# A gated scan layer whose gates are computed block by block inside the LSTM loop before it

## The chip, the core and the metric

The kernel runs on one core of one Trainium2 chip. TensorE (PE in the profile, with its weight loads shown apart as PEld), VectorE (DVE), ScalarE (ACT), GpSimd (POOL) and SyncE (SP, which only issues DMAs here) run their own instruction streams and meet at semaphores. The metric is the time of one execution in microseconds on the device, smaller is better.

## What is computed

`x` has 4 batch rows, 1024 time steps and 512 features. Four layers follow each other, each added to its input: a sparsifying mask, an LSTM, a gated scan, a second LSTM.

```python
x = x + mask_layer(x, cond)                 # |x| >= a sampled threshold
x = x + lstm(x, cond, Wx1, Wh1, b1)         # 1024 steps, h0 = cond
x = x + gated(x, cond, W_f, b_f, W_i, b_i, W_h, b_h)
x = x + lstm(x, cond, Wx3, Wh3, b3)

def gated(x, h0, ...):
    f, i = sigmoid(x @ W_f.T + b_f), sigmoid(x @ W_i.T + b_i)
    s = f + i + 1e-8
    f_norm, new_info = f / s, (i / s) * (x @ W_h.T + b_h)
    lc = cumsum(log(f_norm + 1e-8), axis=time)
    scaling = exp(lc[last] - lc_shifted_by_one)
    return cumsum(scaling * new_info, axis=time) + exp(lc) * h0
```

The gated layer needs its whole input before the last term `lc[last]` is known, but each column of `f_norm` and `new_info` needs only the same column of `x`.

## The kernel before, in words

Everything stays on the chip between the layers. `xa` and `xb` hold activations with features on the 128 partitions: 4 chunks (NC) of 128 features, and 4096 columns (1024 steps times 4 batch rows) in each. `scratch` holds weights and work buffers. Tensors of the first LSTM have the prefix `p_`, of the second `q_`, of the scan layer `g_`.

**The LSTMs.** `lstm` first prepares: bias rows, largest weights, weights split into two f16 parts (ACT writes the high parts, L479 and L487, DVE the low parts, L583 and L589), the first products with `x` (PE, L402). Then a hardware loop runs 128 rounds of 8 steps. A round has two halves, v = 0 and 1, of 4 steps, u = 0 to 3. A step is one chain: PE multiplies the last hidden state by the weights (`h_product`, L409), DVE transposes the sums (L597) and adds the parts (L602), ACT takes tanh and sigmoid (L497 to L508), DVE makes the new cell and hidden state (L605 to L623), and PE may start again. The units are dealt with in two halves, A and B, so that the engines overlap inside a step. While PE waits for the next hidden state it makes products of `x` for the next half round (`x_product`, L402, with `bias_product`, L397, at u = 0). POOL runs beside this: at each half round it splits the `x` of a later half into parts (`parts_of_x`, L355, L356, L359) and adds the hidden states that were made to `xa` (L389). ACT, DVE, PE and POOL each run their own copy of the loop; the order in each is the order of the code, and semaphores link them. The last of the preparation on SP is the load of the three gate weights, 1 MB each.

**The scan layer.** `gated_scan` transposes the gate weights (PE L727, DVE L771), then walks over 4 chunks times 8 blocks of 512 columns. For a block PE makes three products (L738), ACT two sigmoids and the logarithm (L750, L752, L754), DVE the sum, its reciprocal and three products (L780 to L790). Behind a chunk's blocks come its 4 batch rows: a log scan (DVE L797), two exponentials (ACT L759, L761), a product, a second scan and a sum (DVE L803, L805, L808), and POOL adds the layer's input (L718). The rows of chunk c lie between the blocks of chunk c+1; those of the last chunk lie alone at the end. Then the weights of the second LSTM are loaded.

**The end.** `store` transposes `xb` back and writes the output.

Of the kernel before, what the change touches and what calls it, by code (L numbers as in the profile page):

```python
# [21 lines left out]
P = 128  # L22
# [16 lines left out]
NF = NC // 2  # L39

# [38 lines left out]
def load_and_sparsify(nc, m, x, cond, lstm_loads):  # L79


    with ExitStack() as ctx:
        s = Sems(nc, ctx, "a_", "x0 x1 cond weights id0 tp cpv cps one absd recs recl expd thd zs cum le "
                                "hot gat gate2 msk upd recp")
# [19 lines left out]
        def _(sp):  # L104
# [10 lines left out]
            for dst, src in lstm_loads:  # L115
                load_weight(dst, src, sp, s["weights"])
            sp.wait_ge(s["weights"], 16 * len(RUNS) * NC * len(lstm_loads))

# [132 lines left out]
def lstm(nc, m, tag, x_all, weights, wh, b, wh_there, also_load=()):  # L251
# [7 lines left out]
    with ExitStack() as ctx:  # L259
        s = Sems(nc, ctx, tag, "bias biasd biasp exponent usual sxb xh xscaled xhi xw sq vmax root prep zero br0 ones amaxk amax amaxall cond dbl hi lo next "  # L260
                               "gates_a tr_a pre_a g_a pr_a c_a tc_a hi_a h_a "
                               "gates_b tr_b to_b pre_b preo_b g_b pr_b c_b tc_b hi_b h_b xadd "
                               + " ".join(f"wh{k}" for k in range(wh_there, NC)))
# [23 lines left out]
        class Half:  # L287


            def __init__(self, name, chunk):  # L290
# [15 lines left out]
                self.tanh_c = pst("TC" + name)[:, 0:M]  # L306
                self.sig_o = sbt("SIGO" + name, [P, M])

        first, second = Half("A", 0), Half("B", NF)
        assert first.o[1] == second.gif[0]  # L310
# [18 lines left out]
        def _(sp):  # L329
            for k in range(wh_there, NC):  # L330
                load_weight(stage, wh, sp, s[f"wh{k}"], [k])
# [12 lines left out]
            for dst, src in also_load:  # L344
                sp.dma_start(dst, src).then_inc(s["next"], 16)
            sp.wait_ge(s["biasp"], 16 * 3 * NJ)
            if also_load:
                sp.wait_ge(s["next"], 16 * len(also_load))

        @block.gpsimd  # L350
        def _(pool):
# [10 lines left out]
            nc.gpsimd.memset(ONES[:], 0.0).then_inc(s["ones"], 1)  # L362
            nc.gpsimd.memset(HH[:], 0.0).then_inc(s["xadd"], 2)
# [15 lines left out]
            with pool.Fori(0, ROUNDS) as r:  # L379
                for v in range(2):  # L380
# [8 lines left out]
                    nc.gpsimd.tensor_tensor(here, here, HH[:, v].rearrange("p u (c b) -> p c u b", b=B), ALU.add).then_inc(s["xadd"], 1)  # L389

        @block.tensor
        def _(pe):
# [25 lines left out]

            pe.wait_ge(s["biasp"], 16 * 3 * NJ)
# [19 lines left out]
            with pe.Fori(0, ROUNDS) as r:  # L439
                for v in range(2):  # L440
                    for u in range(V):
# [19 lines left out]
                        if u == V - 1:  # L461
                            last.then_inc(s["xw"], 1)

        @block.scalar
        def _(act):
# [24 lines left out]

            def steps(scale, half_scale):
                nc.scalar.activation(one_sig[:], m.eps[:], ACT.Sigmoid)
                with act.Fori(0, ROUNDS) as r:
# [429 lines left out]
```

## Time and profile before

| | us |
|---|---|
| median of 3 runs (7898.89 to 7899.87) | 7899.61 |
| the profiled execution | 7896.71 |
| its span in the trace | 7894.5 |
| loop of the first LSTM, 245.5 to 3785.5 | 3540.0 |
| scan layer, 3785.5 to 4265.9 | 480.4 |
| preparation of the second LSTM, to 4325.8 | 59.9 |
| loop of the second LSTM, to 7867.0 | 3541.2 |

In the page of the profile, PE is busy 68% of the span, DVE 70%, ACT 29%, POOL 11%; the two loops make up nine tenths of it. The mean granted TensorE clock is 0.976 of full speed: full (2.4 GHz) in both loops, partly at half (1.2 GHz) in the stages between. One should read such a profile stage by stage. In a loop of dependent steps the time is the length of the chain through the engines, so an engine's busy share tells little; in the scan layer it is a question of which engine's work does not fit beside the others'.

### The profile page before, as it was taken

How to read it: one execution, taken by the hardware profiler on the slowest of the kernel's cores; microseconds unless marked ns; L12 is line 12 of the kernel's file. 1: busy time of each engine (PE TensorE's matmuls, PEld its weight loads, DVE VectorE, ACT ScalarE, POOL GpSimd, SP SyncE). 2: the span in 40 equal slices, each digit the busy share in tenths (PEclk: the TensorE clock that was granted, in tenths of full speed). 3: DMA queues.
4: the chain of work that ended last, by engine and by line, in shares of the span. 5: the costliest groups of instructions: out<-in, count | busy, mean ns of one | idle time of the engine just before them, and what ended most of it. 6: DMA issues, size and time to landing. Idle time of an engine off the chain costs nothing. (4 is left out here: it accounts for less than half of the span.)

```text
span 7894.5 us, 402402 instructions
## 1 busy us (share of the span) xinstructions
PE 5371.6 (68%) x169280; PEld 4152.5 (53%) x169280; DVE 5546.4 (70%) x35379; ACT 2263.5 (29%) x12741; POOL 843.5 (11%) x2143
## 2 busy tenths in 40 slices
PE   1577777666777777666983776667777776667776
PEld 0455555555555555555431555555555555555555
DVE  7766777776666677776678777776666777766666
ACT  4322222222222222222354222222222222222222
POOL 5100000000000000000013000000000000000000
PEclk5899999999999999999996999999999999999999
DMA  2000000000000000000001000000000000000001
GB/s 85 17 0 0 0 0 0 0 0 0 0 0 0 0 0 0 0 0 0 0 0 43 0 0 0 0 0 0 0 0 0 0 0 0 0 0 0 0 0 43
DMA packets 32261, 37.24 MB, mean 5 GB/s; under 512 B 6112, under 2 KB 22496, under 8 KB 32224
## 3 DMA queue, kind: packets, MB, share of 16 engines
q1 hardware_dynamic: 32224, 36.76, 1.4%
q8 instruction: 21, 0.34, 0.0%
q14 instruction: 16, 0.13, 0.0%
HBM read 28.34 MB, written 8.39 MB: 5 GB/s over the span
## 5 line engine op out<-in xcount | busy, mean ns | idle before, releaser
L409 PE MATMUL q_PA<-scratch,q_H 128*8 128x256 f16 (+1 forms) x32768 | 1258.3, 274 | 1058.9 <-DVE q_H L623 1058.9
L409 PE MATMUL p_PA<-scratch,p_H 128*8 128x256 f16 (+1 forms) x32768 | 1257.5, 274 | 1059.0 <-DVE p_H L623 1059.0
L409 PEld LDWEIGHTS q_PA<-scratch,q_H 128*8 128x8 f16 (+1 forms) x32768 | 647.8, 90 | 1487.4 <-DVE q_H L623 1346.8
L409 PEld LDWEIGHTS p_PA<-scratch,p_H 128*8 128x8 f16 (+1 forms) x32768 | 647.3, 90 | 1487.4 <-DVE p_H L623 1346.8
L409 PE MATMUL q_PB<-scratch,q_H 128*8 128x256 f16 (+1 forms) x32768 | 1250.1, 273 | 0.0
L409 PE MATMUL p_PB<-scratch,p_H 128*8 128x256 f16 (+1 forms) x32768 | 1249.6, 273 | 0.0
L597 DVE STREAM_TRANSPOSE q_GT<-q_PA 128x192 f32<-128x192 f32 (+1 forms) x2048 | 526.3, 295 | 744.7 <-PE q_PA L409 744.7
L597 DVE STREAM_TRANSPOSE p_GT<-p_PA 128x192 f32<-128x192 f32 (+1 forms) x2048 | 526.3, 295 | 743.8 <-PE p_PA L409 743.8
L409 PEld LDWEIGHTS q_PB<-scratch,q_H 128*8 128x8 f16 (+1 forms) x32768 | 834.7, 92 | 59.9
L409 PEld LDWEIGHTS p_PB<-scratch,p_H 128*8 128x8 f16 (+1 forms) x32768 | 834.1, 92 | 60.2
L497 ACT ACTIVATE q_GBA<-q_PREA 128x24 f32<-128x24 f32 x1024 | 194.8, 190 | 1898.0 <-DVE q_PREA L602 1898.0
L497 ACT ACTIVATE p_GBA<-p_PREA 128x24 f32<-128x24 f32 x1024 | 195.0, 190 | 1896.6 <-DVE p_PREA L602 1896.6
L597 DVE STREAM_TRANSPOSE q_GT<-q_PB 128x192 f32<-128x192 f32 (+1 forms) x2048 | 639.5, 312 | 0.0
L597 DVE STREAM_TRANSPOSE p_GT<-p_PB 128x192 f32<-128x192 f32 (+1 forms) x2048 | 639.4, 312 | 0.0
L389 POOL TENSOR_TENSOR xb<-xb,q_HH 128x64 f32 x256 | 81.9, 320 | 3164.3 <-DVE q_H L623 3164.3
L389 POOL TENSOR_TENSOR xa<-xa,p_HH 128x64 f32 x256 | 81.7, 319 | 3163.7 <-DVE p_H L623 3163.7
L602 DVE TENSOR_TENSOR q_PREA<-q_GT 128x24 f32<-128x24 f32 (+1 forms) x2048 | 368.2, 180 | 34.9
L602 DVE TENSOR_TENSOR p_PREA<-p_GT 128x24 f32<-128x24 f32 (+1 forms) x2048 | 368.0, 180 | 34.9
L738 PE MATMUL g_z<-xa,scratch 128*128 128x512 f32 x768 | 352.2, 620 | 48.2 <-DVE scratch L790 45.6
L623 DVE SCALAR_TENSOR_TENSOR q_H<-q_HH,q_H 128x8 f16<-128x8 f32 x2048 | 342.1, 167 | 35.5
L623 DVE SCALAR_TENSOR_TENSOR p_H<-p_HH,p_H 128x8 f16<-128x8 f32 x2048 | 341.9, 167 | 35.4
L615 DVE TENSOR_TENSOR p_HH<-p_SIGOB,p_TCB 128x8 f32<-128x8 f32 x1024 | 166.2, 162 | 251.9 <-ACT p_TCB L508 251.9
(220 smaller groups left out, 9260.0 us busy)
## 6 DMA issues: line engine op xcount, KB each, us to landing
scratch<-in_x_dram SPq DMA_DIRECT2D x8, 1024.0 KB, 5.4
out_dram<-xa SPq DMA_DIRECT2D x16, 512.0 KB, 6.0
xb<-in_L_cond_Wx_dram SPq DMA_DIRECT2D x8, 384.0 KB, 6.4
xb<-in_L_cond_Wh_dram SPq DMA_DIRECT2D x8, 384.0 KB, 6.2
xa<-in_L_cond_Wx_dram SPq DMA_DIRECT2D x8, 384.0 KB, 5.9
xa<-in_L_cond_Wh_dram SPq DMA_DIRECT2D x8, 384.0 KB, 6.0
xb<-in_L_cond_Wx_dram SPq DMA_DIRECT2D x8, 128.0 KB, 6.7
xb<-in_L_cond_Wh_dram SPq DMA_DIRECT2D x8, 128.0 KB, 6.5
```

The source lines that it names most:

```text
L389: nc.gpsimd.tensor_tensor(here, here, HH[:, v].rearrange("p u (c b) -> p c u b", b=B), ALU.add).then_inc(s["xadd"], 1)
L409: last = nc.tensor.matmul(half.banks[buf][Q * j:Q * j + rows, 0:GA * Q], H[:, u, k, 0:rows], w16[:, part, k, j, half_cols(half)], start=False,
L497: nc.scalar.activation(first.tanhs, first.pre_gif.rearrange("p (n m) -> p n m", n=3), ACT.Tanh, scale=half_scale).then_inc(s["g_a"], 1)
L597: return nc.vector.transpose(GT[:, lo:hi, :].rearrange("p g n -> p (g n)"), half.banks[v][:, (lo - half.at) * Q:(hi - half.at) * Q])
L602: return nc.vector.tensor_tensor(by_unit(dst), GT[:, lo:hi, at:at + B], GT[:, lo:hi, at + B:at + 2 * B], ALU.add)
L615: return nc.vector.tensor_tensor(HH[:, v, u, half.cols], half.sig_o[:], half.tanh_c, ALU.mult)
L623: return nc.vector.scalar_tensor_tensor(nxt[:, :, B:2 * B], by_unit(HH[:, v, u, half.cols]), H_SCALE, nxt[:, :, 0:B], ALU.mult, ALU.subtract)
L738: last = nc.tensor.matmul(banks[w * 2 + n % 2][:], wt[:, w, k, c * P:(c + 1) * P], m.xa[:, k, blk * TBB:(blk + 1) * TBB], start=(k == 0), ...
```

## The change

The gates of the scan layer, down to `f_norm` and `new_info`, are no longer made in `gated_scan` for all columns. They are made in the loop of the first LSTM, one piece of 128 features by 128 columns in each round from the fifth on (124 pieces: 31 blocks of 128 columns times 4 chunks; a block of columns is finished by 4 rounds and worked on in the next 4). The 32nd block is left for `gated_scan`. In numbers per such round:

- POOL copies the gate weights of the round's chunk, 128 x 1536 values, from `scratch` to a fixed place in `xb` at the start of the round, since the place of the weights changes with the round.
- PE makes the three gate products of 4 matmuls each, 128 x 128 by 128 x 128, in f32 into a bank `Z`: after the `x` products of steps (v, u) = (0, 2), (0, 3) and (1, 0).
- ACT makes sigmoid, sigmoid and the biased copy, 128 columns each, after step (1, 0).
- POOL adds the two gates, adds 1e-8, multiplies by the reciprocal and by the candidate: five operations on 128 x 128.
- DVE makes the reciprocal in two halves of 64 columns, at the start of steps (1, 2) and (1, 3).
- SP stores the 128 KB to a tensor `kept` in device memory.

Before the loop the gate weights are loaded at the start of SP's list and not at its end, transposed by PE into eight banks and copied back by ACT (12 copies of 128 x 512). The loop is written twice: 4 rounds without this work, then two nested loops of 31 and 4. Both halves' `tanh_c` now share a bank, in both LSTMs. In `gated_scan` the 2 MB pieces of `kept` are loaded, the last block is computed, the logarithm runs over whole chunks of 4096 columns, and the scans are as they were, with no blocks between them. Its weights loads for the second LSTM start earlier. The biases' loads move to the first stage.

The core of the diff:

```diff
+AHEAD = V
+AB = P
+LATE = T * B // AB - 1
+RPB = AB // UB
+EARLY = LATE - 2
+GATES_AT = ((0, 2), (0, 3), (1, 0))
...
+        def all_rounds(eng, a_round):
+            if not front:
+                with eng.Fori(0, ROUNDS) as r:
+                    a_round(r)
+                return
+            with eng.Fori(0, AHEAD) as r:
+                a_round(r)
+            with eng.Fori(1, ROUNDS // RPB) as block:
+                with eng.Fori(0, RPB) as c:
+                    a_round(eng.snap(block * RPB + c), c, block)
...
+                for n in range(AHEAD, ROUNDS):
+
+                    sp.wait_ge(s["ninfo"], n - AHEAD + 1)
+                    sp.dma_start(front.stored(n % RPB, n // RPB - 1), NORM[:]).then_inc(s["stored"], 16)
+                    if n == ROUNDS - 2:
+                        sp.wait_ge(s["stored"], 16 * (1 + RPB * EARLY))
+                        for c in range(1):
+                            sp.dma_start(front.ratios(c, 0, EARLY), front.stored_ratios(c, 0, EARLY)).then_inc(s["next"], 16)
+                sp.wait_ge(s["stored"], 16 * (1 + ROUNDS - AHEAD))
...
+                if c is not None:
+                    nc.gpsimd.tensor_copy(front.chunk, front.wt_chunk(c)).then_inc(s["chunk"], 1)
...
+                    if c is not None and v == 0:
+                        front_n = pool.snap(r - (AHEAD - 1))
+                        pool.wait_ge(s["fic"], front_n)
+                        nc.gpsimd.tensor_tensor(GS[:], FIC[:, 0], FIC[:, 1], ALU.add).then_inc(s["fi1"], 1)
+                        pool.wait_ge(s["fi1"], front_n)
+                        nc.gpsimd.tensor_tensor(GS[:], GS[:], EPS[:], ALU.add).then_inc(s["gsum"], 1)
+                        pool.wait_ge(s["rec"], front_n)
+                        nc.gpsimd.tensor_tensor(FIC[:, 1], FIC[:, 1], GS[:], ALU.mult).then_inc(s["inorm"], 1)
+                        pool.wait_ge(s["stored"], pool.snap(r * 16 - 16 * (AHEAD - 1)))
+                        nc.gpsimd.tensor_tensor(NORM[:, 0], FIC[:, 0], GS[:], ALU.mult)
+                        pool.wait_ge(s["inorm"], front_n)
+                        nc.gpsimd.tensor_tensor(NORM[:, 1], FIC[:, 2], FIC[:, 1], ALU.mult).then_inc(s["ninfo"], 1)
+
...
+            def turn(n):
+                w, k = divmod(n, NC)
+                if n >= len(turned):
+                    pe.wait_ge(s["cw"], n - len(turned) + 1)
+                for h in range(NC):
+                    last = nc.tensor.transpose(turned[n % len(turned)][:, h * P:(h + 1) * P],
+                                               front.natural[:, w * NC + h, k * P:(k + 1) * P], m.ident[:])
+                last.then_inc(s["tw"], 1)
...
+                        if c is not None and (v, u) in GATES_AT:
+                            w = GATES_AT.index((v, u))
+                            if w == 0:
+                                pe.wait_ge(s["xadd"], pe.snap(r * 2 + 2))
+                                pe.wait_ge(s["chunk"], pe.snap(r - (AHEAD - 1)))
+                            for k in range(NC):
+                                last = nc.tensor.matmul(Z[:, w * AB:(w + 1) * AB], front.chunk[:, w * NC + k, :],
+                                                        xt[:, k, bass.ds(block * AB - AB, AB)], start=(k == 0), stop=(k == NC - 1))
+                            if w == 2:
+                                last.then_inc(s["z"], 1)
...
+                for n in range(3 * NC):
+                    w, k = divmod(n, NC)
+                    act.wait_ge(s["tw"], NC * (w + 1))
+                    nc.scalar.activation(front.wt[:, w, k, :], turned[n % len(turned)][:], ACT.Copy).then_inc(s["cw"], 1)
...
+                        if c is not None and u == V:
+                            act.wait_ge(s["z"], act.snap(r - (AHEAD - 1)))
+                            for w, f in enumerate((ACT.Sigmoid, ACT.Sigmoid, ACT.Identity)):
+                                last = nc.scalar.activation(FIC[:, w], Z[:, w * AB:(w + 1) * AB], f, bias=m.bias2[:, w, bass.ds(c, 1)])
+                            last.then_inc(s["fic"], 1)
...
+                        if c is not None and v == 1 and u >= 2:
+                            if u == 2:
+                                dve.wait_ge(s["gsum"], dve.snap(r - (AHEAD - 1)))
+                            part = GS[:, (u - 2) * AB // 2:(u - 1) * AB // 2]
+                            last = nc.vector.reciprocal(part, part)
+                            if u == 3:
+                                last.then_inc(s["rec"], 1)
...
+            def logarithm(c):
+                if c == 0:
+                    act.wait_ge(s["fn"], 1)
+                act.wait_ge(s[f"r{c}"], 16)
+                nc.scalar.activation(lr(c), lr(c), ACT.Ln, bias=m.eps[:]).then_inc(s["ln"], 1)
...
+            for c in range(NC):
+                done = EARLY if c == 0 else 0
+                sp.dma_start(front.ratios(c, done, LATE), front.stored_ratios(c, done, LATE)).then_inc(s[f"r{c}"], 16)
+                if c < 2:
+                    sp.dma_start(ni_buf[c][:, 0:LATE * AB], front.stored_infos(c)).then_inc(s[f"n{c % 2}"], 16)
+            for c in range(2, NC):
+                sp.wait_ge(s["sn"], (c - 1) * B)
+                sp.wait_ge(s["hid"], (c - 1) * B)
+                sp.dma_start(ni_buf[c % 2][:, 0:LATE * AB], front.stored_infos(c)).then_inc(s[f"n{c % 2}"], 16)
+            sp.wait_ge(s["z"], 3)
+            sp.wait_ge(s["out"], NF * B)
+            load_weight(weights[0], wx, sp, s["next"])
             sp.wait_ge(s["out"], (NC - 1) * B)
-            load_weight(weights[0], wx, sp, s["next"])
```

POOL in a round of the first LSTM's loop (L379 before, L350 after). Before:

```order
L379 ISA
L383 REGISTER_ALU
L355 ISA
L355 TENSOR_TENSOR p_XC<-xa,p_SXB 128x64
L356 TENSOR_TENSOR p_XH<-xa,p_SXB 128x16x4
L357 REGISTER_ALU
L359 TENSOR_TENSOR p_XH<-p_XC,p_XH 128x16x4
L386 ISA
L389 ISA
L389 TENSOR_TENSOR xa<-xa,p_HH 128x4x16
L355 ISA
L355 TENSOR_TENSOR p_XC<-xa,p_SXB 128x64
```

After, from the start of the round, and then from the addition to `xa` of the first half on:

```order
L426 COPY xb<-scratch 128x1536
L429 ISA
L430 REGISTER_ALU
L395 ISA
L395 TENSOR_TENSOR p_XC<-xa,p_SXB 128x64
```

```order
L436 TENSOR_TENSOR xa<-xa,p_HH 128x4x16
L439 REGISTER_ALU
L440 TENSOR_TENSOR p_GS<-p_FIC 128x128
L442 TENSOR_TENSOR p_GS<-p_GS,p_EPS 128x128
L444 TENSOR_TENSOR p_FIC<-p_FIC,p_GS 128x128
L445 ISA
L446 TENSOR_TENSOR p_NORM<-p_FIC,p_GS 128x128
L448 TENSOR_TENSOR p_NORM<-p_FIC 128x128
L395 ISA
L395 TENSOR_TENSOR p_XC<-xa,p_SXB 128x64
```

A copy stands ahead of the split of `x` for the first half, and five operations stand between the addition and the split for the second half.

PE in step (0, 3) and the start of the next one, before (`p_PA` and `p_PB` are the banks of the two halves):

```order
L409 MATMUL p_PA<-scratch,p_H 32x256 x16
L409 MATMUL p_PB<-scratch,p_H 32x256 x12
L409 MATMUL p_PA<-scratch,p_H 32x256 x16
L409 MATMUL p_PB<-scratch,p_H 32x256 x20
L402 MATMUL p_PB<-xb,p_XH 32x256 x16
L443 REGISTER_ALU
L409 MATMUL p_PA<-scratch,p_H 8x256 x16
```

After:

```order
L470 MATMUL p_PA<-scratch,p_H 32x256 x16
L470 MATMUL p_PB<-scratch,p_H 32x256 x12
L470 MATMUL p_PA<-scratch,p_H 32x256 x16
L470 MATMUL p_PB<-scratch,p_H 32x256 x20
L463 MATMUL p_PB<-xb,p_XH 32x256 x16
L547 MATMUL p_Z<-xa,xb 128x128 x4
L521 REGISTER_ALU
L470 MATMUL p_PA<-scratch,p_H 8x256 x16
```

Four gate matmuls stand behind the `x` products, where PE waited for the next hidden state.

DVE at step (1, 2), before and after:

```order
L618 SCALAR_TENSOR_TENSOR p_H<-p_SIGOB,p_TCB 128x2x4
L623 SCALAR_TENSOR_TENSOR p_H<-p_HH,p_H 128x2x4
L632 REGISTER_ALU
L597 STREAM_TRANSPOSE p_GT<-p_PA 128x192
L597 STREAM_TRANSPOSE p_GT<-p_PA 128x64
```

```order
L726 SCALAR_TENSOR_TENSOR p_H<-p_HH,p_H 128x2x4
L737 REGISTER_ALU
L739 RECIPROCAL p_GS<-p_GS 128x64
L742 REGISTER_ALU
L700 STREAM_TRANSPOSE p_GT<-p_PA 128x192
L700 STREAM_TRANSPOSE p_GT<-p_PA 128x64
```

Half of the reciprocal stands ahead of the transposition that waits for PE.

## Rows read from the trace of the kernel before

**Rows 1.** Busy time by stage: PE, PEld, DVE, ACT, POOL, clock, DMA share, GB/s

```profile
245.50:3785.50 3540.00, 2478.68 (x83979) 1974.59 (x83968) 2476.40 (x17408) 938.10 (x6144) 311.65 (x1024) 1.00 0.00 0
3785.50:4265.90 480.40, 357.64 (x816) 155.98 (x816) 356.32 (x237) 213.10 (x204) 72.49 (x18) 0.88 0.04 13
```

**Rows 2.** Order of time, steps' starts: start us, us, engine, line, out<-in, [idle before]

```profile
2011.43 0.34 PEld L409 LDWEIGHTS p_PA<-scratch,p_H 128*32 128x32 f16 x16 [1.36 <-DVE p_H L623]
...
2014.88 0.32 PEld L409 LDWEIGHTS p_PA<-scratch,p_H 128*8 128x8 f16 x16 [1.36 <-DVE p_H L623]
...
2016.31 0.52 DVE L597 STREAM_TRANSPOSE p_GT<-p_PA 128x192 f32<-128x192 f32 x2 [0.72 <-PE p_PA L409]
...
2018.43 0.22 PEld L409 LDWEIGHTS p_PA<-scratch,p_H 128*16 128x16 f16 x12 [1.26 <-DVE p_H L623]
```

**Rows 3.** The same view, last rows of the scan layer

```profile
4226.46 4.03 POOL L718 TENSOR_TENSOR xb<-xb,xa 128x1024 f32<-128x1024 f32 x1 [8.52 <-DVE xb L808]
4226.49 6.15 DVE L797 TENSOR_TENSOR_SCAN g_LC<-one,xb 128x1024 f32<-128x1024 f32 x1
...
4232.56 1.97 DVE L803 TENSOR_TENSOR scratch<-scratch,xb 128x1024 f32<-128x1024 f32 x1
...
4245.11 1.97 DVE L803 TENSOR_TENSOR scratch<-scratch,xb 128x1024 f32<-128x1024 f32 x1
...
4251.39 2.02 DVE L803 TENSOR_TENSOR scratch<-scratch,xb 128x1024 f32<-128x1024 f32 x1
...
4261.60 4.03 POOL L718 TENSOR_TENSOR xb<-xb,xa 128x1024 f32<-128x1024 f32 x1 [4.30 <-DVE xb L808]
```

**Rows 4.** The same view, L602 in two steps, POOL beside the second

```profile
2013.31 0.17 DVE L602 TENSOR_TENSOR p_PREA<-p_GT 128x24 f32<-128x24 f32 x1
...
2016.36 0.32 POOL L355 TENSOR_TENSOR p_XC<-xa,p_SXB 128x64 f32<-128x64 f32 x1 [0.20 <-issue]
...
2016.64 0.32 POOL L356 TENSOR_TENSOR p_XH<-xa,p_SXB 128x64 f16<-128x64 f32 x1
2016.74 0.27 DVE L602 TENSOR_TENSOR p_PREA<-p_GT 128x24 f32<-128x24 f32 x1
```

**Rows 5.** The same view, consecutive weight loads of the scan layer's gate products

```profile
3807.00 0.19 PEld L738 LDWEIGHTS g_z<-xa,scratch 128*128 128x128 f32 x1 [0.24 <-issue]
3807.43 0.19 PEld L738 LDWEIGHTS g_z<-xa,scratch 128*128 128x128 f32 x1 [0.24 <-issue]
```

**Rows 6.** Groups by line and shape: count | busy us, mean ns | idle before

```profile
L782 DVE RECIPROCAL g_GS<-g_GS 128x512 f32<-128x512 f32 x32 | 107.3, 3353 | 1.1
...
L759 ACT ACTIVATE xb<-g_LC 128x1024 f32<-128x1024 f32 x16 | 34.1, 2131 | 48.1 <-DVE g_LC L797 48.1
...
L754 ACT ACTIVATE xb<-g_F,eps 128x512 f32<-128x512 f32 x32 | 23.1, 722 | 167.3 <-DVE g_F L784 167.3
...
L761 ACT ACTIVATE g_LC<-g_LC 128x1024 f32<-128x1024 f32 x16 | 16.9, 1058 | 0.5
L759 ACT ACT_TABLE_LOAD x13 | 16.7, 1283 | 0.2
```

**Rows 7.** DMA issues of the page: KB each, us from issue to landing

```profile
scratch<-in_L_cond_W_h_dram SPq DMA_DIRECT2D x1, 1024.0 KB, 10.3
```

**Rows 8.** Order of time, end of the first LSTM's preparation

```profile
229.13 9.90 ACT L487 ACTIVATE xb<-xb,p_sc 128x512 f16<-128x512 f32 x16 [2.60 <-PE p_PB L429]
...
245.55 0.62 PE L409 MATMUL p_PA<-scratch,p_H 128*8 128x256 f16 x16
```

**Rows 9.** Groups of POOL's instructions over the whole span

```profile
L134 POOL TENSOR_TENSOR scratch<-mk 128x1024 f32<-128x1024 f32 x16 | 44.8, 2799 | 76.6 <-DVE mk L219 76.6
...
L371 POOL TENSOR_SCALAR xa<-xa 128x512 f32<-128x512 f32 x4 | 6.0, 1488 | 2.8 <-DVE q_amaxk L527 2.8
L361 POOL MEMSET p_BR<- 128x2048 bf16 x1 | 1.8, 1804 | 0.3 <-POOLq L82 0.3
```

**Rows 10.** The page's costliest groups, ACT's first tanh of a step

```profile
L497 ACT ACTIVATE p_GBA<-p_PREA 128x24 f32<-128x24 f32 x1024 | 195.0, 190 | 1896.6 <-DVE p_PREA L602 1896.6
```

More of the change, by code:

```diff
@@ L116, in _ @@
                 load_weight(dst, src, sp, s["weights"])
+            with nc.allow_non_contiguous_dma(reason="small vectors, features to partitions"):
+                for dst, src in small:
+                    sp.dma_start(dst, src).then_inc(s["small"], 16)
             sp.wait_ge(s["weights"], 16 * len(RUNS) * NC * len(lstm_loads))
+            sp.wait_ge(s["small"], 16 * len(small))
         @block.gpsimd
@@ L329, in _ @@
         def _(sp):
+            if front:
+                for dst, src in front.loads:
+                    sp.dma_start(dst, src).then_inc(s["next"], 16)
             for k in range(wh_there, NC):
@@ L417, in _ @@
             in_between, rest = of_first[:BETWEEN], of_first[BETWEEN:]
+            def turn(n):
[6 more added lines that the diff above has]
+                last.then_inc(s["tw"], 1)
+            if front:
+                pe.wait_ge(s["next"], 16 * len(front.loads))
+                for n in range(len(turned)):
+                    turn(n)
             pe.wait_ge(s["biasp"], 16 * 3 * NJ)
@@ L438, in _, with a_round @@
             last.then_inc(s["xw"], 1)
-            with pe.Fori(0, ROUNDS) as r:
+            if front:
+                for n in range(len(turned), 3 * NC):
+                    turn(n)
+                pe.wait_ge(s["cw"], 3 * NC)
+            def a_round(r, c=None, block=None):
                 for v in range(2):
@@ L667, in gated_scan @@
+def gated_scan(nc, m, front, pad, weights, wx, wh, ahead):
     with ExitStack() as ctx:
-        s = Sems(nc, ctx, "g_", "next tw cw z f i gs rg fn inm ni ln one lc ex0 ex1 sn hid sum out small")
+        s = Sems(nc, ctx, "g_", "next z f cand gs rg fn inm ni tail ln one lc ex0 ex1 sn hid sum out "
+                                + " ".join(f"r{c}" for c in range(NC)) + " n0 n1")
         sbt = lambda n, shape, dt=F32: ctx.enter_context(nc.sbuf_tensor("g_" + n, shape, dt))
-        banks = [ctx.enter_context(nc.psum_tensor(f"g_z{i}", [P, 512], F32)) for i in range(8)]
@@ L679, in gated_scan @@
-        items = [(c, n) for c in range(NC) for n in range(TB)]
+        ni_buf = [m.scratch[:, i * XCOLS:(i + 1) * XCOLS] for i in range(2)]
         block = ctx.enter_context(nc.Block())
@@ L721, in _ @@
         def _(pe):
[L722 to L736 removed]
+            for w in range(3):
+                for c in range(NC):
@@ L761, in exponentials @@
                 nc.scalar.activation(lc[:, 1:T + 1], lc[:, 1:T + 1], ACT.Exp).then_inc(s["ex1"], 1)
-            blocks_and_scans(gates, exponentials, lambda c, b, q: None)
+            logarithm(0)
+            for c in range(NC):
+                if c + 1 < NC:
+                    logarithm(c + 1)
+                for b in range(B):
+                    exponentials(c, b, c * B + b)
         @block.vector
```

183 lines of the change are left out of this document (86 added, 97 removed).

## The prediction

> **What bounds the kernel now.** I read the stages first, then the order of time inside a round, then the groups. The busy times by stage [rows 1] show a loop in which PE and DVE are each busy 2480 of 3540 us: no engine is full, the chain of 1024 steps is the time. One step is 3.44 to 3.55 us; in it PE sits idle 1.26 to 1.36 us and DVE 0.72 us before the next work comes [rows 2]. That idle time is what the change wants to use. The scan layer takes 480.4 us with PE busy 358 and DVE 356 of it [rows 1]: two nearly full engines, then a tail of four rows alone.
>
> The second thing to see is how DVE and POOL meet. In the tail, a log scan on DVE starts 0.03 us after POOL's addition and takes 6.15 us, while the addition takes 4.03 [rows 3]: the scan did nothing until the addition was over. The same is there in the loop on a small scale: L602 starts at 2016.74 while L356 runs from 2016.64 to 2016.96, is recorded with 0.27 us where it has 0.17 in other steps, and the following step comes 3.55 us after the one before and not 3.44 [rows 2, 4]. So a POOL operation that reads SBUF stops a DVE operation with two inputs from SBUF. This decides the case, since the change puts six operations of POOL into each round.
>
> **What the scan layer gives back.** After the change it has no blocks. Its start: the last block's 48 matmuls are 96 records of 128 columns. A record of 512 columns comes every 0.43 us [rows 5], so 128 columns need at least 0.107; a weight load takes 0.19 in the same rows. I take 0.15: 64 records until the second gate are 9.6 us (6.9 to 12.2). Then the second gate's four sigmoids of 128 columns: 512 columns take 0.72 and 1024 take 1.06 [rows 6], and 24 take 0.19 [rows 10], so 128 take about 0.3, together 1.2. DVE's sum, reciprocal (3.35 [rows 6]) and product make 4.9. The logarithm over 4096 columns at about 0.7 ns a column is 3.2; a second one, the exponential's table (1.28) and the first exponential (2.13 [rows 6]) are 6.6 more, and 0.8 passes at the stage's beginning: the first hidden scan starts at about 26 us. The loads do not bind: 4.3 MB are wanted by then, and the three 1 MB loads of gate weights, sent within 1.7 us of each other, have all landed after 10.3 us [rows 7].
>
> From there the tail's rhythm holds for all 16 rows: 12.55 us from one product L803 to the next with a log scan and POOL's addition between, 6.28 without [rows 3]. 14 x 12.55 + 6.3 = 182.0, and from the last L803 to the end of the last addition 4265.6 - 4251.4 = 14.2. The layer is then 26 + 182 + 14 = 222 us (216 to 232) where it was 480: **-258 us**. The 4.03 us of POOL's addition stand inside each 12.55; who adds up DVE's own work alone promises 60 us too much.
>
> **What the preparation costs.** ACT is free at 239.0; PE ends the products of `x` and starts the loop at 245.55 [rows 8]. ACT's first four copies fit in between. The other eight wait for transpositions that stand behind those products: 1 us until the eighth, then 8 x 0.7 = 5.6, an operation of 512 columns each [rows 6]. **+7 us** (5 to 10). The three gate-weight loads now stand ahead of the bias's, which DVE wants only after its reductions, some 18 us into the stage: hidden. The stores of the loop find idle queues (DMA share 0.00 [rows 1]); SP's wait for `ninfo` has only stores behind it. The last store ends with the last addition, 0 to 1 us. The preparation of the second LSTM keeps its 60 us.
>
> **What a round of the loop costs, 124 times.**
>
> - POOL's copy. No row shows a copy on POOL. Bounds: writing alone, 1804 ns for 2048 elements, is 0.88 ns each, so 1536 take 1.45 us with the start; one input with arithmetic, 1488 ns for 512, is 2.9 each, 4.4 us [rows 9]. A copy has no arithmetic, so I take the lower, 1.45. It starts where L355 did, 1.48 us after the step's first weight load (2016.36 - 2014.88), and L602 wants its inputs at 1.86 [rows 2, 4]. The copy's record would end at 2.93. In [rows 4] L602 lost 0.10 while the record overlapped 0.22, so the lock is free 0.12 before a record's end: 2.93 - 0.12 - 1.86 = 0.95 us lost on the chain. The three small operations behind it now fall into the busy part of DVE, 0.1 each, less the 0.10 already paid: 0.15. Together **1.1** (0.95 to 4.1).
> - POOL's five operations of 128 columns: 64 columns take 0.32 [rows 4] and the slope is at most 2.6 ns (L134, 2799 for 1024 [rows 9]), so 0.45 each. The sums come when ACT has finished, about 1.1 us into step (1, 1), and end near 2.0: almost clear. The multiplications begin after the second half of the reciprocal, 1.3 us into step (1, 3): the first is clear, the second holds L602 until 2.1, the third and the split behind it cost 0.1 each. **0.4** (0 to 2.0).
> - DVE's reciprocals: 3353 ns for 512 is 6.3 ns a column [rows 6], 64 take about 0.5, in an idle of 0.72 [rows 2]: hidden, **0**. If the sum came late the whole step would stand, which I price in the range.
> - ACT's three operations, 0.9 us, in an idle of 1.85 before the next tanh (1896.6 by 1024 [rows 10]): **0**.
> - PE's gate products: 8 records between 0.107 and 0.19 are 0.9 to 1.5 us, into an idle of 1.36 in two places and about 1.15 in the third (the bias products stand there). **0.2** (0 to 1.0).
>
> Sum 1.7 us a round, 211 us. In all: 7896.7 - 258 + 7 + 211 = 7857 for an execution like the profiled one; the median stood 3 us above it, so **7860 us**, 0.5% faster. A measurement of this kernel tells 0.2%, 16 us, from no change. The point where it turns is (258 - 7) / 124 = 2.02 us a round: the forecast is only 0.3 us a round away from it, and this is the honest state of the matter.
>
> The Trainium skill, "SBUF — State Buffer", section "SBUF: two separate sides", has the rule that speaks against this change: the port pair that DVE and GpSimd share is an exclusive lock, held for the whole instruction, taken by GpSimd operations and by DVE ones with two SBUF inputs. The trace agrees at 6.15 us for the scan. By the same skill, "GPSIMD Engine Reference", section 3.1 (Elementwise — side-by-side cycle accounting), a GpSimd body of at most two operations an element is bound at 1.03 cycles of 1.2 GHz; worked out from it, a copy of 1536 would be 1.3 us, and the sum 19 us lower, as an estimate. No run shows that yet.
>
> **The rivals.**
>
> - Slower: the copy runs as the arithmetic of one input does. 4.4 us, 4.0 us of them on the chain, put a round at 4.6 us: 7860 + 124 x 2.9 = 8220. It decides from a copy of 1.8 us on. For it: L371 is the only one-input row of POOL that reads; against it: a copy computes nothing. Half way, at 2.4 us, gives 7975.
> - Slower, by PE: weight loads of full f32 tiles can't hide behind 128 columns (0.19 against 0.107), the hidden state finds PE busy, 1.0 a round: 7960. For it, the load's 0.19 in every row; against it, loads do hide behind 512 columns, spaced by 0.43.
> - Faster by much: the copy, with one input, doesn't stop DVE, or falls before L602. Then a round costs 0.6 and the time is 7725. Nothing shown excludes it: every stop seen is by an addition or multiplication of two inputs.
> - Nothing is lost in the loop at all: 7650. It needs both lock and PE to be harmless, and [rows 4] speak against it.
>
> **How the numbers follow.** Forecast, 7800 to 7884 : 0.37. Large gain, under 7800: 0.12. PE or a copy somewhat longer, 7884 to 8090: 0.33. The slow copy, above 8090: 0.18. The range leaves out most of the last and the deepest gains: 7710 to 8090. Faster by over 0.2% takes all of the first but a little, and the second: 0.48; same 0.10; slower 0.42. The likeliest case alone is 7800 to 7884.
>
> **What would show it.** The scan layer near 222 us and its rows 12.55 us apart; if it isn't, the first term is wrong. In the loop of the first LSTM, rounds of 27.66 + 1.7 us: the copy's duration in POOL's rows, L705 (the former L602) in the first step recorded with about 1.1 us instead of 0.17, the idle before the transposition of steps (1, 2) and (1, 3) filled by the reciprocal, and PE's idle before the hidden products near 0.1 where gates were placed. The first four rounds, without gates, should be as before. The prediction is wrong if the copy has another duration than 1.45, if L705 doesn't wait for it, or if the three steps with gate products are longer than the others by more than 0.1 us. Only the first LSTM may change: the second's 3541 us should stand, or the shared bank costs something.

## Result, and the profile after

The changed kernel takes 7878.4 us (median), the kernel before 7898.9; the ratio is 0.9973, with an interval of 0.9963 to 0.9984. The forecast was 7860, the range 7710 to 8090. So the kernel is 0.27% faster: the scan layer gives 256 us, the loop of the first LSTM takes 231 back, the preparation 5.

| | before | after |
|---|---|---|
| median | 7898.9 | 7878.4 |
| preparation of the first LSTM | 245.5 | 250.6 |
| its loop | 3540.0 | 3771.0 |
| scan layer | 480.4 | 224.3 |

Busy time by stage of the kernel after, to be held against [rows 1]; the columns are start and end, length, PE, PEld, DVE, ACT, POOL, the clock, the DMA share and GB/s:

```profile
0.00:250.60 250.60, 40.54 (x312) 33.94 (x313) 180.52 (x236) 130.25 (x176) 121.56 (x60) 0.58 0.25 80
250.60:4021.60 3771.00, 2896.91 (x86944) 2358.23 (x86944) 2785.43 (x17656) 1065.61 (x6518) 760.53 (x1768) 0.99 0.02 5
4021.60:4245.90 224.30, 12.58 (x96) 12.42 (x96) 201.01 (x74) 76.67 (x54) 66.33 (x18) 0.53 0.25 92
```

PE took 418 us of work into its loop, POOL 449. The loop is 231.0 us longer, 1.86 us for each of the 124 rounds that carry gates. The turn was forecast at 2.02.

Where these 1.86 us are shows, for the most part, in one round in order of time (start us, us, engine, line, out<-in, idle before). Of the first step here are the transposition, POOL's operations and the first three VectorE operations behind them, which answer to [rows 2, 4]. It is the first of the four rounds of a block:

```profile
2014.54 0.32 POOL L436 TENSOR_TENSOR xa<-xa,p_HH 128x64 f32 x1 [1.38 <-DVE p_H L726]
2015.11 0.52 DVE L700 STREAM_TRANSPOSE p_GT<-p_PA 128x192 f32<-128x192 f32 x2 [0.82 <-PE p_PA L470]
2015.15 1.46 POOL L426 COPY xb<-scratch 128x1536 f32 x1 [0.29 <-issue]
2015.55 1.11 DVE L705 TENSOR_TENSOR p_PREA<-p_GT 128x24 f32<-128x24 f32 x1
...
2016.57 0.37 DVE L700 STREAM_TRANSPOSE p_GT<-p_PB 128x192 f32<-128x192 f32 x1
2016.57 0.32 POOL L395 TENSOR_TENSOR p_XC<-xa,p_SXB 128x64 f32<-128x64 f32 x1
...
2016.91 0.28 DVE L708 SCALAR_TENSOR_TENSOR p_PRA<-p_GBA 128x16 f32<-128x16 f32 x1
```

L705, 0.17 us in an undisturbed step, is recorded with 1.11: it stands until POOL's copy is over, and behind it the second transposition (one PSUM input, 0.37 as ever) waits in DVE's queue. Held for 0.94 us (1.11 less 0.17), that is until 2016.49, it is let go 0.12 before the copy's record ends at 2016.61.

Not every round is like this one. L705 stands 1.06 to 1.12 us in the 31 rounds that start a block, and 0.95 to 0.96 in the 93 others, where POOL starts the copy without the 0.29 us of issue and so earlier after the step's first product (1.32 us instead of 1.58). The next round:

```profile
2044.44 1.46 POOL L426 COPY xb<-scratch 128x1536 f32 x1
2044.99 0.96 DVE L705 TENSOR_TENSOR p_PREA<-p_GT 128x24 f32<-128x24 f32 x1
```

The second place is the round's last step, where three of the five new POOL operations run straight into the three small ones of before:

```profile
2040.39 0.46 POOL L444 TENSOR_TENSOR p_FIC<-p_FIC,p_GS 128x128 f32<-128x128 f32 x1 [6.14 <-DVE p_GS L739]
2040.81 0.46 POOL L446 TENSOR_TENSOR p_NORM<-p_FIC,p_GS 128x128 f32<-128x128 f32 x1
2041.02 0.30 DVE L705 TENSOR_TENSOR p_PREA<-p_GT 128x24 f32<-128x24 f32 x1
2041.22 0.46 POOL L448 TENSOR_TENSOR p_NORM<-p_FIC 128x128 f32<-128x128 f32 x1
...
2041.66 0.35 DVE L705 TENSOR_TENSOR p_PREB<-p_GT 128x32 f32<-128x32 f32 x1
...
2041.92 0.33 DVE L711 SCALAR_TENSOR_TENSOR p_GBA<-p_PRA 128x8 f32<-128x8 f32 x1
...
2042.45 0.28 DVE L705 TENSOR_TENSOR p_PREA<-p_GT 128x8 f32<-128x8 f32 x1
```

Each of the four DVE operations has 0.17 to 0.20 in undisturbed steps, and is held 0.10 to 0.16 here: 0.54 us.

The third place is in the step behind the copy. In 16 of the 31 rounds that start a block TensorE's granted clock falls to its half level (1.2 GHz) as step (0, 1) begins, and stays there for most of it. Before it fell, PE had sat idle 1.62 us before the hidden products of step (0, 0) and 2.01 before those of step (0, 1), since the copy held L705. The first products of one such step, and a stretch behind them (columns as in the table by stage):

```profile
2135.58 0.93 PE L470 MATMUL p_PA<-scratch,p_H 128*16 128x256 f16 x16 [2.01 <-DVE p_H L726]
```

```profile
2136.00:2139.00 3.00, 3.00 (x64) 2.16 (x58) 0.87 (x6) 0.19 (x1) 0.00 (x0) 0.50 0.00 0
```

The same 16 matmuls take 0.61 us at the full clock. The 16 steps are 17.9 us too long together, 0.14 a round. The other 15 such rounds have the same idle time and no fall, and no row shows what sets them apart; the 93 others, with 1.75 us of idle time there, have no fall, nor has the loop before.

Taken over rounds 9 to 128 of the traces, from PE's first hidden product of a step to that of the next, a round is:

| step | before | after | longer | what stands there |
|---|---|---|---|---|
| (0, 0) | 3.55 | 4.39 | 0.84 | the copy holds L705 |
| (0, 1) | 3.44 | 3.59 | 0.15 | TensorE at half clock in 16 rounds |
| (1, 0) | 3.44 | 3.60 | 0.16 | PE's products, see experiment 5 |
| (1, 1) | 3.44 | 3.60 | 0.16 | the sum L442 holds L705 for 0.17 |
| (1, 3) | 3.45 | 3.99 | 0.54 | the four operations above |

The other three steps stayed within 0.01. That is 1.85 of the 1.86.

DVE's reciprocals, on the other hand, cost nothing: 0.55 us in the idle time before a transposition, which is only shorter for it:

```profile
2036.33 0.55 DVE L739 RECIPROCAL p_GS<-p_GS 128x64 f32<-128x64 f32 x1
...
2037.13 0.51 DVE L700 STREAM_TRANSPOSE p_GT<-p_PA 128x192 f32<-128x192 f32 x2 [0.24 <-PE p_PA L470]
```

In the scan layer the rows have the rhythm of [rows 3]: 12.53 to 12.80 us from one product L914 to the next, the longest where a chunk begins and a small copy stands between, as here. Two products L914 and what is between them:

```profile
4086.25 1.97 DVE L914 TENSOR_TENSOR scratch<-scratch,xb 128x1024 f32<-128x1024 f32 x1
...
4092.70 4.03 POOL L843 TENSOR_TENSOR xb<-xb,xa 128x1024 f32<-128x1024 f32 x1 [8.51 <-DVE xb L919]
4092.72 6.14 DVE L903 TENSOR_TENSOR_SCAN g_LC<-one,xb 128x1024 f32<-128x1024 f32 x1
4098.79 0.20 DVE L910 COPY scratch<-g_FIC 128x128 f32<-128x128 f32 x1
...
4099.02 2.01 DVE L914 TENSOR_TENSOR scratch<-scratch,xb 128x1024 f32<-128x1024 f32 x1
```

The second LSTM's loop did not move (3537.7 us from its first hidden product to its last, 3537.8 before); its PREA additions take 180 ns on the mean, those of the first LSTM 248 (both shapes together), in the profile's groups:

```profile
L705 DVE TENSOR_TENSOR p_PREA<-p_GT 128x24 f32<-128x24 f32 (+1 forms) x2048 | 507.8, 248 | 35.0
...
L705 DVE TENSOR_TENSOR q_PREA<-q_GT 128x24 f32<-128x24 f32 (+1 forms) x2048 | 367.9, 180 | 34.9
```

That one pair of rows holds 140 of the 231 us.

### The profile page after: what moved, and what is told of

It reads as the page before. It is cut to its first block and busy times, and to the rows that moved or that the text cites. A ratio compares the mean times of both kernels' runs of the same rounds, so it can differ in the third digit from the quotient of the medians.

```text
span 7874.4 us, 410188 instructions
## 1 busy us (share of the span) xinstructions
PE 5453.9 (69%) x171584; PEld 4399.5 (56%) x171584; DVE 5701.7 (72%) x35464; ACT 2262.2 (29%) x12975; POOL 1286.5 (16%) x2888
## 5 line engine op out<-in xcount | busy, mean ns | idle before, releaser
L705 DVE TENSOR_TENSOR p_PREA<-p_GT 128x24 f32<-128x24 f32 (+1 forms) x2048 | 507.8, 248 | 35.0
L547 PE MATMUL p_Z<-xa,xb 128*128 x2976 | 430.9, 288 | 0.0
L547 PEld LDWEIGHTS p_Z<-xa,xb 128*128 128x128 f32 x2976 | 360.0, 191 | 78.6 <-issue 78.6
L705 DVE TENSOR_TENSOR q_PREA<-q_GT 128x24 f32<-128x24 f32 (+1 forms) x2048 | 367.9, 180 | 34.9
```

The costliest lines, as they stand in the source:

```text
L547: last = nc.tensor.matmul(Z[:, w * AB:(w + 1) * AB], front.chunk[:, w * NC + k, :], xt[:, k, bass.ds(block * AB - AB, AB)], start=(k == 0) ...
L705: return nc.vector.tensor_tensor(by_unit(dst), GT[:, lo:hi, at:at + B], GT[:, lo:hi, at + B:at + 2 * B], ALU.add)
```

## Experiments

The theory: the loop's loss is DVE held by POOL's operations that read SBUF. The rivals: the added work itself is too much for the chain (PE's products, or the wait for the copied weights); any copy through SBUF costs this; the nested loops and their waits cost it. Experiments 1, 2 and 6 and the first run of experiment 3 are one execution each; the others are four, which lay within 2.6 to 6.9 us of each other.

**1. One part made small at a time.** Lines of the three edits:

```
tiny_copy    nc.gpsimd.tensor_copy(front.chunk[:, 0:1, :], front.wt_chunk(c)[:, 0:1, :])
tiny_five    the five GpSimd operations on [:, 0:1] of FIC, GS, EPS and NORM
short_gates  for k in range(1):   instead of   for k in range(NC):
```

> The changed kernel, but POOL copies only the first 128 of the 1536 columns of the gate weights in a round; PE multiplies by whatever stands in the rest, so the gates are not the real ones. Theory (the lock): in the changed kernel's trace the first step of a round is 0.95 us longer than the same step before, because L705 waits 0.94 us for the 1.46 us copy. A copy of about 0.2 us ends before L705 wants its inputs, so a round loses 0.95 us less: 124 x 0.95 = 118 us, about 7758 us. Rival (the written-twice, nested loop and the extra instructions cost the time, the wait is only where it shows): less than 20 us gained, 7856 or more.

Measured 7755.4 us: 123 under the changed kernel, 0.99 us a round. The trace divides it: 0.83 in step (0, 0), and 0.15 in step (0, 1), since without the hold TensorE's clock never falls in the loop. The 0.95 of the expectation was read from the one round above; the mean is lower, and the clock makes up for it.

> The changed kernel, but POOL's five operations on the gates run on 1 column and not on 128, so the stored gates are not the real ones; order, waits and all else stand. Theory: steps (1, 1) and (1, 3) are 0.14 and 0.54 us longer because these operations and the split behind them hold DVE's two-input operations. With operations of 0.1 us nearly all of it goes, but the split of x stays in its new place: 0.5 to 0.65 a round, 62 to 80 us, 7796 to 7815 us. Rival (ACT's and PE's extra work makes those steps longer): under 10 us gained.

Measured 7804.7: 74 less, 0.59 a round. It is all in the two steps of the five operations: 0.16 in (1, 1), which is then as long as before the change, and 0.42 in (1, 3), where 0.12 stays, since the split of `x` still stands there. The copy's step is as long as in the changed kernel (4.39 on the mean). What an operation on POOL costs is not its length but how far it reaches into DVE's two-input work.

> The changed kernel, but PE makes one matmul and not four for each gate, so the gates are not the real ones. Theory: only step (1, 0), where the bias products stand too, is longer for PE's sake, by 0.15 us: 124 x 0.15 = 19 us, 7858 us. Rival (the gate products also delay the other steps by address updates and full-width weight loads): 50 us or more.

Measured 7850.3: 28 less, 0.23 a round. Not all of it is PE's time: step (1, 0) is 0.16 shorter and step (1, 1) 0.04 longer, and in step (0, 1) 0.10 is gone, because TensorE's clock fell in 10 rounds here and not in 16. The products themselves cost some 0.12 to 0.16; the matmuls aren't the loss, but they aren't free.

**2. All added work made small at once** (the three edits together; reciprocals and activations on one column, gate products of one column):

> The added work is cut to almost nothing with its waits kept: the copy, the five GpSimd operations, both reciprocals and the three activations work on one column, each gate has one matmul of one column instead of four of 128 (the gates are not computed). What is left is the loops' own cost: the loop of rounds is now two nested loops with the first four rounds apart, and the small instructions' issue and waits. The sum over the steps of one round left 0.08 us unexplained. Theory: 0 to 0.15 us a round is left, 7648 to 7670. Rival: the nested loops or the waits cost a good part of the loss: above 7700.

Measured 7649.7: 229 less, 1.84 a round. The rival of the loops falls: nested loops and waits cost 3 us at most. From its loop's first hidden product at 251.95 to the scan layer's first product at 3795.98 are 3544 us; in the changed kernel the loop's end is 1.0 before that product, so the loop took 3543 here, against 3540 before the change. The three single edits give 0.99 + 0.59 + 0.23 = 1.81, so nearly all the loss is theirs (of the clock's part, some is counted in the first and again in the third).

**3. The copy with all its values, placed elsewhere.** On POOL in three pieces, the second and third behind `h_b` of the next two steps:

```
-  nc.gpsimd.tensor_copy(front.chunk, front.wt_chunk(c)).then_inc(s["chunk"], 1)
+  nc.gpsimd.tensor_copy(front.chunk[:, 0:NC, :], front.wt_chunk(c)[:, 0:NC, :])
...
+  for w in range(1, 3):
+      pool.wait_ge(s["h_b"], pool.snap(r * U + (w + 1)))
+      last = nc.gpsimd.tensor_copy(<the w-th NC tiles>)
...
```

> The changed kernel with POOL's copy cut in three pieces of 512 columns: the first where the copy was, the second and third each after the hidden state of the next two steps, where DVE has no two-input operation for 1.1 us. All values are the real ones. Theory (it is where the lock falls that costs, not how much POOL does): a piece of 0.5 us from 1.48 us on holds L705 for at most 0.1 us, the others nothing: 0.85 to 0.95 a round, 105 to 118 us, 7758 to 7771 us. Rival (POOL's total work in a round counts): nothing gained, 7876 us or, with more instructions, above.

Measured 7755.4, the same as with hardly any copy. Order of time, POOL's pieces and the DVE operations that the whole copy used to hold:

```profile
2017.58 0.61 POOL L426 COPY xb<-scratch 128x512 f32 x1
2018.13 0.17 DVE L710 TENSOR_TENSOR p_PREA<-p_GT 128x24 f32<-128x24 f32 x1
...
2020.63 0.61 POOL L435 COPY xb<-scratch 128x512 f32 x1 [1.40 <-DVE p_H L731]
...
2021.62 0.17 DVE L710 TENSOR_TENSOR p_PREA<-p_GT 128x24 f32<-128x24 f32 x1
```

The first piece ends as L710 starts, the second 0.38 before it. Same engine, same bytes, no loss: it is the overlap that costs. TensorE's clock does not fall in this loop either. Then the same copy on ScalarE:

```
+  if c is not None and u < 3:
+      nc.scalar.activation(front.chunk[:, u * NC:(u + 1) * NC, :],
+                           front.wt_chunk(c)[:, u * NC:(u + 1) * NC, :], ACT.Copy)
```

> ScalarE makes the copy of the weights, as three pieces of 512 columns in the first three steps of a round, each issued after the step's last tanh; everything else is as in the changed kernel. If the 0.95 to 1.0 us that VectorE waits at the start of a round is due to GpSimd making the copy (both sides of the two-input VectorE instructions in SBUF held off), ScalarE's copy costs nothing of it: about 7757, as the copy cut into pieces gave 7755.4. If any engine's copy of 128x1536 f32 costs that time, for SBUF's bandwidth or for the weights' wait on TensorE, it stays near 7878. If ScalarE's pieces of about 0.6 us delay its next activations, up to 3 x 0.3 us a round come back: 7757 to 7868.

Measured 7764.8 (ratio to before 0.9831, 0.9814 to 0.9847). ScalarE's copy holds nobody, so "any copy through SBUF" falls. It is 9 us behind split_copy. There POOL's three small operations came behind the first piece; here, without it, they start earlier, and L395 and L396 hold L710, by 0.18; the 9 us are 0.08 a round:

```profile
2022.28 0.32 POOL L395 TENSOR_TENSOR p_XC<-xa,p_SXB 128x64 f32<-128x64 f32 x1 [0.29 <-issue]
2022.56 0.32 POOL L396 TENSOR_TENSOR p_XH<-xa,p_SXB 128x64 f16<-128x64 f32 x1
2022.59 0.35 DVE L710 TENSOR_TENSOR p_PREA<-p_GT 128x24 f32<-128x24 f32 x1
```

**4. No POOL in the added work.** As act_copy, ScalarE's three operations one step earlier, and (the last lines in words):

```
-GATES_AT = ((0, 2), (0, 3), (1, 0))
+GATES_AT = ((0, 1), (0, 2), (0, 3))
...
-  (GpSimd: two additions, three products)
+  if u == 1:   GS = (FIC[:, 0] + 1e-8) + FIC[:, 1];  reciprocal(GS[:, 0:48])        on VectorE
+  elif u == 2: reciprocal(GS[:, 48:])
+  else:        the three products
```

> As act_copy, and the gates' sum, both reciprocals and the three products all on VectorE, in its idle time at the start of the last three steps of a round (sum and reciprocal of 48 columns, reciprocal of 80 columns, three products); the gates' matmuls one step earlier; GpSimd keeps only what it did before the change. If the loop's loss of 1.86 us a round is the hold of VectorE by GpSimd (0.95 copy, 0.68 five operations) plus 0.15 of TensorE, and VectorE's 0.72 us of idle time hides what is put there, 0.15 to 0.3 us a round is left: 7655 to 7690. If VectorE has no room for them, they cost their own durations, some 1.5 us a round, against the 0.68 saved: 7840 to 7870.

Measured 7653.9 us (ratio to before 0.9691, 0.9675 to 0.9707): 4 us above the kernel that computes next to nothing of the gates. The last step of the round, in order of time:

```profile
2050.81 0.62 PE L458 MATMUL p_PA<-scratch,p_H 128*32 128x256 f16 x16 [1.07 <-DVE p_H L719]
2051.44 0.28 DVE L740 TENSOR_TENSOR p_FIC<-p_FIC,p_GS 128x128 f32<-128x128 f32 x1
2051.64 0.28 DVE L742 TENSOR_TENSOR p_NORM<-p_FIC,p_GS 128x128 f32<-128x128 f32 x1
2051.85 0.29 DVE L744 TENSOR_TENSOR p_NORM<-p_FIC 128x128 f32<-128x128 f32 x1
...
2052.69 0.17 DVE L698 TENSOR_TENSOR p_PREA<-p_GT 128x24 f32<-128x24 f32 x1
...
2054.26 0.61 PE L458 MATMUL p_PA<-scratch,p_H 128*8 128x256 f16 x16 [1.08 <-DVE p_H L719]
```

Three products in 0.70 us of DVE's idle time, and 3.45 us from step to step. On POOL they took 1.3 us and, with the three small operations behind them, held four others. What is left against the old loop stands mostly in the step after these, where POOL's small operations hold L698 for 0.18 us; before the change they held it for 0.10 [rows 4]. That step is 0.09 longer than before. The rival, that DVE has no room, falls.

**5. The gates' place alone.** The changed kernel, and of experiment 4 only the line `GATES_AT`:

> As the changed kernel, but the three gates' matmuls stand behind steps 2, 3 and 4 of a round instead of steps 3, 4 and 5. TensorE waits 1.07 to 1.08 us for h before a plain step and only 0.86 before the step behind one that starts a half round, where it also makes eight bias products; a gate's products take 1.16. Theory: the gate behind step 5 is the one that shows (the step behind it was 3.60 instead of 3.45), and moving it takes back 0.15 us a round, 18 us: 7855 to 7865. Rival: each gate costs the same wherever it stands, and the time stays at 7878.

Measured 7854.4, 0.9955 of before in the same comparison (0.9938 to 0.9971); the changed kernel was at 0.9973. By these ratios 15 us less, 0.12 a round; the intervals overlap, so the size leans on the trace. There step (1, 0) takes 3.43 instead of 3.60 and step (1, 1) 0.04 more, a gain of 0.13 (the fall of the clock is still there, in 11 rounds that cost 17 us). The trace shows PE with the idle time of 1.07 before the hidden products of a plain step, and no idle time where products of 1.16 us stand:

```profile
2015.12 1.16 PE L547 MATMUL p_Z<-xa,xb 128*128 x8
...
2018.56 1.16 PE L547 MATMUL p_Z<-xa,xb 128*128 x8
...
2023.13 0.61 PE L470 MATMUL p_PA<-scratch,p_H 128*16 128x256 f16 x16 [0.85 <-DVE p_H L726]
2026.77 0.62 PE L470 MATMUL p_PA<-scratch,p_H 128*24 128x256 f16 x16 [1.28 <-DVE p_H L726]
2030.21 0.62 PE L470 MATMUL p_PA<-scratch,p_H 128*32 128x256 f16 x16 [1.07 <-DVE p_H L726]
```

The 0.85 is behind a step that starts a half round and also makes eight bias products; there 1.16 us do not fit, in the others almost.

**6. The scan layer's lock.** The constant that both scans read is put in PSUM:

```
+unit = ctx.enter_context(nc.psum_tensor("g_unit", [P, 512], F32))
-running = m.one[:].broadcast_to([P, T])
+running = unit[:, 0:1].broadcast_to([P, T])
```

> In the scan layer the constant one that both scans read as their first input lies in PSUM instead of SBUF; nothing else is changed. If GpSimd's addition holds off VectorE instructions because these have two inputs in SBUF, the logarithm's scan (6.15 us beside the addition of 4.03) now runs in about 2.1 beside it, and the multiply behind it waits for the addition's last 1.9 us: rows of 10.6 instead of 12.55, the time 30 us lower, 7845 to 7850. If the scan is held off whatever its inputs are, rows stay at 12.55 and the time at 7878. If a scan that reads PSUM is slower, each of the 32 scans costs that too.

Measured 7841.9, 36 us less:

```profile
4085.70 4.04 POOL L844 TENSOR_TENSOR xb<-xb,xa 128x1024 f32<-128x1024 f32 x1 [6.34 <-DVE xb L921]
4085.72 2.29 DVE L905 TENSOR_TENSOR_SCAN g_LC<-g_unit,xb 128x1024 f32<-128x1024 f32 x1
4087.93 1.89 DVE L912 COPY scratch<-g_FIC 128x128 f32<-128x128 f32 x1
...
4096.40 2.29 DVE L905 TENSOR_TENSOR_SCAN g_LC<-g_unit,xb 128x1024 f32<-128x1024 f32 x1
4098.61 3.66 DVE L916 TENSOR_TENSOR scratch<-scratch,xb 128x1024 f32<-128x1024 f32 x1
```

The scan beside the addition takes 2.29 where it took 6.15; the operation behind it is held for the rest (a product 3.66 instead of 2.0). Then the next row's scan goes between product and hidden scan, and POOL waits for that product:

```
+  pool.wait_ge(s["sn"], min(q + 2, NC * B))
...
   nc.vector.tensor_tensor(ni, ni, row(lr(c), b), ALU.mult).then_inc(s["sn"], 1)
+  if q + 1 < len(items):
+      log_scan(*items[q + 1])
```

> As ones_psum, and VectorE makes the next row's logarithm scan between a row's multiply and its hidden scan, so that both scans (2.29 each, one input in PSUM) stand in a row; GpSimd's addition of the row before waits for that multiply. If the addition (4.03) holds off only VectorE instructions with all inputs in SBUF, it now lies under the two scans and costs nothing: rows of 2.04 + 2.29 + 2.29 + 2.04 = 8.7 instead of 10.7, the time 7805 to 7815. If it slows the scans too once it lies wholly beside them, rows stay above 10 and the time above 7830.

Measured 7811.4, 31 less again. The two runs stand in different comparisons, in which the kernel before took 7897.7 and 7890.5, so the scan layer's own rows are the surer measure: from its first product to the end of its last addition the changed kernel takes 223.0 us, ones_psum 191.8 and scan_order 164.7, that is 31 and 27 less.

```profile
4090.28 2.27 DVE L906 TENSOR_TENSOR_SCAN g_LC<-g_unit,xb 128x1024 f32<-128x1024 f32 x1
4090.49 4.06 POOL L845 TENSOR_TENSOR xb<-xb,xa 128x1024 f32<-128x1024 f32 x1 [4.30 <-DVE scratch L917]
4092.48 2.25 DVE L921 TENSOR_TENSOR_SCAN xb<-g_unit,scratch 128x1024 f32<-128x1024 f32 x1
4094.76 2.09 DVE L924 SCALAR_TENSOR_TENSOR xb<-g_LC,cond,xb 128x1024 f32<-128x1024 f32 x1
...
4098.59 2.31 DVE L906 TENSOR_TENSOR_SCAN g_LC<-g_unit,xb 128x1024 f32<-128x1024 f32 x1
```

The addition lies under the two scans; a row is 8.4 us on the mean instead of 12.6.

**7. Both together.**

> dve_all and scan_order together: neither touches the other's part. Theory: the sum of both gains, 7653.9 less 62 to 70: 7584 to 7592. If one of them only moved a wait that the other meets again (the scan layer's start waits for the last stored gates and the loads), some of it is lost: up to 7620.

Measured 7588.8 us, ratio to before 0.9616 (0.9600 to 0.9632). From the scan layer's first product to the end of its last addition are 164.7 us, 223.0 in the changed kernel. The gains add up: 65 us under dve_all by the medians, of which some 6 are the difference of the two comparisons (the ratios 0.9691 and 0.9616 make it 59), and 57 by the scan layer's rows (221.5 in dve_all). This is the fastest version. It is the change's idea with every added operation taken off POOL.

## Why the prediction was right

It was right in the mechanism (POOL's hold on DVE decides the loop) and in the sign of each main term. That the time came only 18 us above the forecast is in part luck: the copy was priced too high by about 32 us, POOL's five operations too low by about 37, and a fall of TensorE's clock that cost 18 us stood nowhere in the prediction.

- Scan layer: forecast 222 us, measured 224.3, with rows of 12.53 to 12.80 (12.55) and the first hidden scan's product at 26.9 us (26). The start's terms erred against each other: the logarithm takes 3.65 us for 4096 columns (3.2), while PE's 96 records were over in 12.58 us, 0.13 each (0.15); four activations of 128 columns took 1.14 (1.2).
- Preparation: forecast +7, measured +5. The first four rounds of the loop, which should have been as before, are 0.9 us longer together; in most of the other runs they are not, and the cause stays open.
- POOL's copy: forecast 1.45 us long and 1.1 lost a round (0.95 of it in L705). The copy is 1464 ns. L705 is held about 0.94 us only in the rounds that start a block and 0.79 in three of four, as POOL starts the copy at 1.32 us there and not at the 1.48 of the forecast; the step lost 0.84 on the mean, and nothing is left of the 0.15 for the three small operations behind it. "A copy has no arithmetic, so I take the lower" held; the slow copy at 4.4 us did not come.
- TensorE's clock: the prediction says nothing of it. By holding the chain the copy also left PE idle for 2.01 us, and the fall of the clock in 16 rounds cost 0.14 a round. With it, taking the copy out gives 0.99. That the fall hangs on the copy's hold is shown by the loops without the hold (tiny_copy, loops_only, split_copy, act_copy, dve_all, best), none of which has one; why half of the rounds escape stays open.
- POOL's five operations: forecast 0.4, measured 0.70 by the steps and 0.59 by the run without them. Their length was right (0.45 forecast, 0.46). The step that failed here was "the second holds L602 until 2.1, the third and the split behind it cost 0.1 each": the three products and the small operations form one stretch of 2.3 us in POOL, and four two-input operations of DVE in it are held, L711 too: 0.54, where three were counted (L708 slips through between two of POOL's). Also the sum was not "almost clear": 0.16. This term is low by 0.19 to 0.30 us a round, 24 to 37 us, the largest of the errors.
- PE: forecast 0.2, measured 0.16 in the steps; the 0.23 of short_gates holds some of the clock's part. The idle of 1.36 us that was read is that of the weight loads; the matmuls' own is 1.07 before a plain step and 0.85 behind the bias products. The eight records take 1.16 us, 0.14 apart, so two places cost nothing and the third, which was foreseen, 0.16. By the prediction's own list, a step with gate products longer by more than 0.1 us was a sign against it: for one of the three places this sign came. The rival with PE fully busy did not come.
- Reciprocals, ScalarE's three operations, stores: forecast 0, measured 0.
- Sum: 1.7 forecast, 1.86 measured. Against the sum, the copy is -0.26, the five operations +0.30, the clock +0.14 and PE -0.04, together 0.14 of the 0.16. The difference makes 20 us in the loop, and the errors of the other stages nearly cancel.
- The rivals: "the copy doesn't stop DVE" fell by L705's 1.11 us, "nothing is lost" by the loop's 231 us. The first was priced at 7725 with 0.6 us a round for all else; the runs without the copy's hold gave 7755, as all else is 0.87. The second was priced at 7650, and loops_only, 7649.7, is that case.

The turning point stayed close: 1.86 of 2.02 us. That the change is faster at all hangs on 0.16 us a round, a third of one POOL operation.

The Trainium skill, "GPSIMD Engine Reference", section 3.1, gives 1.03 cycles of 1.2 GHz an element for a simple body. The pieces of 512 columns take 0.61 us and the whole of 1536 takes 1464 ns, (1464 - 611) / 1024 = 0.83 ns a column, 1.0 cycle: the trace agrees, and about 0.18 us of start stand beside it, which is what the estimate of 1.3 us lacked.

## What to carry to other kernels

Idle time of an engine is free only in the stretches in which its operations hold up nobody on the chain: POOL was busy 9% of the old loop and still the wrong place for 3.6 us of work a round, while DVE, the engine on the chain, took the arithmetic of it in its idle 0.72 us (ScalarE the copy), and the round is 0.1 us longer than before the change. So list for each POOL operation which DVE operations with two SBUF inputs stand in its stretch, and cut, move or rehome it by that list; a weight copy can be cut in pieces, a constant operand can go to PSUM. Look at the granted clock step by step too: a mean of 0.99 over the loop hid 18 us. For a transfer of work into a loop, the number to work out first is the turning point per round.

## What was new of the hardware

- A scan of 1024 columns with one input in PSUM and one in SBUF runs in 2.29 us under a POOL addition, one with both in SBUF takes 6.15. For this scan it is where the inputs lie that decides. It was not tried with other operations.
- A one-input copy of DVE, SBUF to SBUF, f32, 128 columns, was held too: L912 with 1.89 us instead of 0.20, until the addition ended. The forecast's rule of two inputs is too narrow. The Trainium skill, "SBUF — State Buffer", section "Who interferes with whom", counts copies of DVE in a two-port mode among those that take the shared pair; the row agrees as far as a copy was held, but does not show the mode.
- TensorE's granted clock fell from full to half inside the loop in 16 of the 31 rounds in which PE had just been idle for 1.62 and then 2.01 us before the hidden products of two steps. In the 93 rounds with 1.75 instead of the 2.01 it did not fall.
- POOL's price for an element differs by kind: copy 0.83 ns, two-input product or sum 2.1 ns ((455 - 190) / 127 from 128 columns and one), one input with arithmetic up to 2.9 [rows 9]. An operation on one column still takes 0.19 us.
- DVE makes the three products of 128 columns at a spacing of 0.20 us, POOL at 0.42.
